# Attention key masking split over two engines instead of three, and image 1's queries and keys placed ahead of image 0's values input

**Trace summary.** One profiled execution on the slowest core, in us unless ns is written; L12 is line 12 of the kernel. 1 busy time (PEld: TensorE's weight loads), 2 busy tenths in 40 slices (PEclk: granted clock), 3 DMA queues, 4 the chain that ended last, 5 costly groups with the idle time before them and its releaser, 6 DMA issues.

```text
span 209.5 us, 12955 instructions; the slowest of 8 cores (206.7 to 209.5 us)
## 1 busy us (share of the span) xinstructions
PE 191.6 (91%) x5918; PEld 161.6 (77%) x5918; DVE 145.9 (70%) x609; ACT 104.3 (50%) x358; POOL 11.4 (5%) x23
## 2 busy tenths in 40 slices
PE   7689999999899999999999999999999999999875
PEld 4445668987788888888898888888888988888653
DVE  2586887726667777777778877777777787777521
ACT  2457475243335545544544555555455445555273
POOL 5260420000000000000000000000000000000000
PEclk9969999999999999999999999999999999999999
DMA  2790000000000000000000000000000000000001
GB/s 71 142 268 19 3 2 0 5 0 3 3 3 3 2 0 0 0 0 0 0 3 0 0 0 0 0 0 2 0 0 0 0 2 0 2 0 3 3 0 38
DMA packets 1489, 3.01 MB, mean 14 GB/s; under 512 B 288, under 2 KB 800, under 8 KB 1472
## 3 DMA queue, kind: packets, MB, share of 16 engines
q1 hardware_dynamic: 1360, 2.69, 5.1%
q10 hardware_dynamic: 112, 0.11, 0.2%
HBM read 2.60 MB, written 0.20 MB: 13 GB/s over the span
## 4 chain that ended last, share of the span: by engine, by line
PE 70%; ACT 14%; DVE 9%; DMA 3%; issue 3%; SPq 0%; DVEq 0%
PE image L1049 24%; PE image L1030 19%; PE sums L1064 9%; ACT ry L490 4%; ACT ry L488 4%; PE image L889 3%; DVE hf L825 3%; ACT sums L496 3%; PE image L1087 2%; PE image L927 2%; DMA vec<-in_vec 2%; ACT sums L494 1%; DMA wrow<-in_wrow 1%; PE image L1210 1%; PE image L935 1%
## 5 line engine op out<-in xcount | busy, mean ns | idle before, releaser
L1030 PE MATMUL image<-hf,band 64*64 64x64 f32 x2352 | 61.0, 221 | 7.2 <-DVE hf L825 7.2
L1030 PEld LDWEIGHTS image<-hf,band 64*64 64x64 f32 x2352 | 52.1, 134 | 12.2 <-DVE hf L825 10.5
L1049 PE MATMUL image<-nf,band 64*64 64x64 f32 x2400 | 58.0, 221 | 0.7 <-issue 0.4
L1049 PEld LDWEIGHTS image<-nf,band 64*64 64x64 f32 x2400 | 52.3, 134 | 2.7 <-issue 0.6
L488 ACT ACTIVATE ry<-image 128x162 f32<-128x162 f32 (+1 forms) x96 | 26.2, 273 | 40.6 <-PE image L1030 39.1
L799 DVE SCALAR_TENSOR_TENSOR rt<-image,ry 128x162 f32<-128x162 f32 (+1 forms) x96 | 27.1, 282 | 20.6 <-ACT ry L490 18.1
L1064 PE MATMUL sums<-hf,con 128*64 128x64 f32 x600 | 33.0, 234 | 0.6 <-DVE hf L818 0.5
L490 ACT ACTIVATE ry<-ry 128x162 f32<-128x162 f32 (+1 forms) x96 | 29.3, 306 | 3.0
L818 DVE SCALAR_TENSOR_TENSOR hf<-image,hf 128x128 f32<-128x128 f32 (+1 forms) x100 | 25.3, 254 | 6.8 <-PE image L1049 6.7
L825 DVE SCALAR_TENSOR_TENSOR hf<-sums,hf 128x128 f32<-128x128 f32 (+1 forms) x100 | 25.3, 254 | 6.1 <-ACT sums L496 5.5
L1064 PEld LDWEIGHTS sums<-hf,con 128*64 128x64 f32 x600 | 23.6, 136 | 7.3 <-DVE hf L818 0.9
(11 more groups left out here) (185 smaller groups left out, 152.9 us busy)
## 6 DMA issues: line engine op xcount, KB each, us to landing
band<-in_band SPq DMA_DIRECT2D x1, 768.0 KB, 9.1
con<-in_con SPq DMA_DIRECT2D x1, 504.0 KB, 6.1
w<-in_w SPq DMA_DIRECT2D x1, 336.0 KB, 10.4
w<-in_w SPq DMA_DIRECT2D x1, 288.0 KB, 9.7
xw<-in_xw SPq DMA_DIRECT2D x1, 192.0 KB, 3.4
x<-in_x SPq DMA_DIRECT2D x1, 192.0 KB, 10.2
out<-out_t SPq DMA_DIRECT2D x2, 96.0 KB, 1.7
wqkv<-in_wqkv ACTq DMA_DIRECT2D x1, 108.0 KB, 3.6
```

The lines of the kernel that those rows point to most:

```text
L1030: mm = nc.tensor.matmul(outer(out, dy, dx), band[rows, 1, c, n], square(hf[rows, j, c]), start=(n == 0), stop=(n == len(NEAR) - 1), skip_g ...
L1049: mm = nc.tensor.matmul(square(out), band[rows, 0, q, n], outer(nf[rows, j, q], dy, dx), start=(n == 0), stop=(n == len(NEAR) - 1), skip_g ...
```

**Starting point.**

| what | value |
|---|---|
| time, median of 3 runs | 210.66 us (210.62 to 210.73) |
| the profiled execution's own time | 211.26 us |
| span of its slowest core (core 3) | 209.5 us |
| spans of all cores | 206.7 to 209.5 us |
| busy on core 3: PE, DVE, ACT, POOL | 191.6, 145.9, 104.3, 11.4 us |
| GpSimd's masked keys on core 3 (7 of them) | 4.3 us busy, mean 620 ns |
| scores of image 0 on core 3 | 3.6 us busy, 2.7 us idle before them, released by DVE's kb |

**Computes.**

```python
h = _rms(x.transpose(0, 2, 3, 1), norm1_w)            # then rolled by 4, cut into 8 x 8 windows
qkv = (win @ w_qkv + b_qkv).reshape(-1, WS * WS, 3, HEADS, hd)     # 8 heads of 12 channels
q, k, v = ...
attn = softmax(einsum('whqd,whkd->whqk', q, k) * scale)
out = einsum('whqk,whkd->whqd', attn, v)
out = out @ w_proj + b_proj
...
h, _ = lax.scan(step, h, None, length=25)             # factorisation: the bulk of the time
```

**Change tried.** DVE makes seven masked keys of image 0 (was four) and five of image 1 (was one); ScalarE keeps one and three; GpSimd, which made three and four, makes none. In DVE's order the scaling of image 1's keys and queries moves ahead of image 0's `xn`. The semaphore of GpSimd's keys, `b_kp`, goes, with TensorE's wait for it.

```diff
-DVE_KEYS, ACT_KEYS = (4, 1), (1, 3)
+DVE_KEYS, ACT_KEYS = (7, 5), (1, 3)
...
             pool.wait_ge(S["ld_vec"], 16)
-            for j in range(IMGS):
-                pool.wait_ge(S["b_kn"], j + 1)
-                for h in range(DVE_KEYS[j] + ACT_KEYS[j], HEADS):
-                    nc.gpsimd.tensor_scalar(kb[:, j, h, :], ks[:, j, :], v(V_BK), v(V_HM + h), ALU.add, ALU.mult).then_inc(S["b_kp"], 1)
-
             pool.wait_ge(S["ld_con"], 16)
...
             scaled(0)
             keys(0)
+            scaled(1)
             for_values(0)
-            scaled(1)
             keys(1)
             for_values(1)
...
                 pe.wait_ge(S["b_ka"], sum(ACT_KEYS[0:j + 1]))
-                pe.wait_ge(S["b_kp"], sum(HEADS - a - b for a, b in zip(DVE_KEYS[0:j + 1], ACT_KEYS)))
```

More of the change, by code:

```diff
@@ L258, in program @@
             a_sq a_var a_ln a_rs a_xn w_fold w_inv w_sums w_rec w_abs w_norm m1_fold
-            b_qk b_kn b_qn b_v b_q b_kh b_kb b_ka b_kp b_va b_s b_mx b_sub b_exp b_pt b_pta b_ptd b_sums b_ln b_rs b_o b_ao b_pb b_pbs b_pr b_h
+            b_qk b_kn b_qn b_v b_q b_kh b_kb b_ka b_va b_s b_mx b_sub b_exp b_pt b_pta b_ptd b_sums b_ln b_rs b_o b_ao b_pb b_pbs b_pr b_h
             c_sq c_var c_ln c_rs c_xn d_f1 d_g d_f2 d_x1 d_clip d_int d_gt d_qn d_hi d_lo diag_made
```

**Estimate beforehand.** The prediction took image 0's score matmuls, on the slowest core, to be bound by its masked keys on DVE. It added a 0.35 us later score start to 210.66 us, giving 211.0 us, range 210.2 to 212.0.

**After the run.** Change in run time: +0.67%.

Over 42 executions of each kernel the median went from 211.61 us to 213.44 us. The ratio of after to before is 1.0067, with a 95% interval of 1.0045 to 1.0089: about 1.4 us slower. That ratio leaves out the executions in which one die was clearly slower at a lower clock, or which were far above the fastest, so it is smaller than the ratio of the two medians (1.83 us apart). The forecast was 211.0 us from 210.66 us, a ratio of 1.0017.

The account below looks back on a forecast made before the run.

Parts of the forecast that it names:

- the price of a key: Image 0's masked keys on DVE: 0.40 us each, 0.32 us apart at best, so seven take 2.32 us against 1.94.
- Its rival: Masked keys on DVE: without GpSimd's contention a key costs only 0.26 us, giving about 210.0 us; faster had chance 0.18.
- A shift of this start passes to the end: Image 0's score matmuls: TensorE runs without a gap from their start, so starting 0.35 to 0.4 us later delays the end.
- the 0.35 us of the forecast's sum: Image 0's scores on TensorE: later start behind seven keys, put at 0.35 to 0.4 us, added as 0.35 us.
- The maxima begin about 1 us later, but transposes sit behind scores of image 1 in TensorE's order, with more slack than that.: Behind image 1's queries and keys on DVE: maxima about 1 us later, covered by slack before TensorE's transposes, no cost added.
- hardly makes the slowest slower: TensorE's clock during the scores: longer idle can slow further cores, but the slowest is already at half clock (0.50).

**Why the forecast was wrong: the price of a key right, what follows it charged at nothing.**

**The main cause.** DVE makes image 0's keys one after another, and seven of them alone take longer than four beside GpSimd's three: 2.34 us against 1.94 to 2.10 us. All that follows on DVE starts later, and TensorE, which waits for it, begins the second scores of image 1 at 8.63 us after the keys were scaled, where before it was 8.09 to 8.28 us. That is about 0.4 us. A kernel that differs from after only in leaving image 0's three keys on GpSimd begins them at 8.22 us and took 207.28 us on undisturbed cores (those that lost no TensorE clock), against 207.71 us with the change and 207.12 us before (the change costs them 0.45 to 0.73 us). With only the order changed such cores took 207.16 us, and with only image 0's keys moved 207.76 us. The kernel as a whole went to 1.0067 of before, about 1.4 us.

**A second part, 0.24 us, lies outside the attention.** With all twelve keys on DVE, DVE pauses for 0.28 us before it scales the MLP's weights (core 0: 24.24 us), with no wait in the profile to account for it. The pause stands on all 40 cores profiled with twelve keys on DVE and on none of 48 with fewer; 0.24 us of it is passed on. It isn't known what makes it; the forecast looked no further than the transposes. The kernel with only image 0's keys moved has no pause, but its second scores start at 8.8 us, because TensorE waits 0.71 us for GpSimd's four keys of image 1; it reaches its 207.76 us in another way.

**The price of a key was right.** The forecast put a key at 0.40 us in length and 0.32 us from one to the next, and seven keys at 2.32 us. They took 400 to 403 ns each and 2.34 us together. Its rival, a key at 0.26 us once GpSimd is quiet, fell with that.

**"A shift of this start passes to the end" was near in the outcome and wrong as a mechanism.** When TensorE alone was made to start image 0's scores up to 0.3 us later, undisturbed cores stayed at 207.27 us: they made it up where the kernel before waits 0.40 us for GpSimd's keys of image 1. What the change does is to delay DVE as well. Image 1's values input stands behind all twelve keys, so the slack of 0.40 us becomes a wait of 0.51 us for that input, and the shift is carried on. That the second scores came about 0.4 us later, close to the 0.35 us of the forecast's sum, is luck. The forecast had read its chain on one core that ran at half clock and had no such wait.

**The step that failed: "The maxima begin about 1 us later, but transposes sit behind scores of image 1 in TensorE's order, with more slack than that."** The slack was 1.14 us on core 0 of before, but the maxima lost 1.4 us or more: they start 5.87 us after image 0's keys are scaled, where before they started 4.3 to 4.5 us after it on cores with full clock whose TensorE was in time. In after, 0.10 us of the slack is left. With image 1's values input moved ahead of image 1's keys, the wait for it went and image 1's first scores returned to 6.06 us; but the transposes then waited 0.30 us for the exponentials behind those maxima, the second pair of scores started at 8.59 us as against 8.63 us with the change, and undisturbed cores stayed at 207.71 us. So there are two limits, one close behind the other, and the forecast had charged for neither.

**That a longer idle "hardly makes the slowest slower" isn't settled.** In the profile the slowest core of before was at half clock behind the keys for 3.4 us and that of after for 6.8 us; the shift between the two cores was 0.17 us at the start of image 0's scores (11.13 and 11.30 us) and 0.94 us at that of image 1's (15.49 and 16.43 us). But the profiles don't tie the longer stretch to the change. Over five profiles of kernels with four of image 0's keys on DVE, 14 of 40 cores fell to half clock there, 5 of them for longer than 3.4 us; over five with seven such keys it was 14 of 40 too, 3 of them for longer. Over all executions the share of cores that lose no clock fell from 0.50 to 0.41, while long losses are nearly as frequent in both kernels (20% and 23% of the cores). Part of the clock is lost elsewhere: in a stretch at half clock some 10 us before the end, which costs 1.3 us. Core 4 of after has it, core 3 of before hasn't, so more than half of the 2.4 us between the slowest cores of the two profiles comes from a place that the forecast didn't look at. 7 of those 40 cores against 11 of 40 have it, too few to say that the change makes it more frequent.

That idle time makes the clock fall behind the keys is shown: with zeros multiplied during the wait, no core fell there. The Trainium skill, page "TensorE: Matmul & The Clock Gate", section "HAM oscillation — how this bites in real kernels", describes the same: a wait throttles TensorE, and the work behind it starts cold. The trace agrees, with 2.90 us of idle and then 0.50 on core 4 of after; core 5, idle for 1.80 us at the same place, stayed at 1.00.

**How the sizes add up.** An undisturbed core that waits for the keys gets its second scores about 0.4 us later and passes on 0.24 us more; on 12 of 43 undisturbed cores TensorE is late by itself and only the 0.24 us counts. That makes 0.5 to 0.6 us, an estimate from these rows; 0.59 us was measured. The mean span of all cores rose by 0.87 us, from 208.01 to 208.88 us. Weighing before's shares of cores by lost clock with the differences between cores of equal loss (0.59 us without loss, then 0.70, 1.09 and 0.85 us) gives 0.70 us; the remaining 0.17 us comes from more cores losing clock. The time goes by the slowest of eight cores and rose more, by some 1.4 us. Eight spans drawn at random from all recorded spans of a kernel have a mean largest span of 210.5 us for before and 211.7 us for after, and the measured means are 210.4 and 211.7 us. So no further cause is needed for the surplus: the slowest of eight is a core that lost clock (in 91% of the executions of before and in all of after), and those rose more and became more frequent. Why they did wasn't isolated.

**The starting point.** The forecast added 0.35 us to 210.66 us, the median of three executions within 0.11 us of each other. The kernel before ranges over some 4 us, but for one execution at 222.22 us, with a median of 211.61 us over 42. That alone is 0.95 us of the miss of 2.4 us in absolute time; the rest is the size of the effect.

**What to carry to other kernels.**

Taking work off a slower engine pays only if the engine that inherits it has room: three more keys cost DVE 0.96 us (3 x 0.32), and the contention they replaced had cost its four keys only 0.58 us (1.94 us against 3 x 0.32 + 0.40 = 1.36 us). Read slack on cores in every clock state, since a core at half clock hides waits that decide on the others. When one wait is removed on paper, name the next one in TensorE's order and its distance; here it was nearly level with it. Compare the two profiles to their ends, and not only where the change acts: a pause of 0.28 us and a clock loss of 1.3 us lay behind it. And three executions that agree don't bound a time that is the slowest of eight cores.

**What the runs showed of the hardware.**

- A `tensor_scalar` of 96x256 fp32 on DVE took 286 ns without a column scalar, 343 ns with one and 400 to 403 ns with two: 57 ns for each.
- The granted clock on record doesn't tell the speed of TensorE's first microseconds. In ten eight-core profiles with no filling, 46 of 80 cores took 1.06 us for the second pair of TensorE's projection matmuls and the other 34 took 0.59 or 0.60 us, all with 1.00 on record. None of the 46 fell to half clock between 8 and 20 us; 28 of the 34 did.
- How long the granted clock stays at 0.50 varies for one and the same kernel: on two cores of the kernel before it lasted from about 10.8 to 14.2 us and from about 10.3 to 17.1 us.
- A stretch of 3.4 us at half clock near the end cost 1.33 us.
- DVE can pause with no semaphore to wait for, at one place of the program and by about the same 0.28 us on every core: 40 of 40 cores with twelve masked keys on DVE, 0 of 48 with five, eight or nine. What makes it is open.
